# Recurrence: backward numerator states into SBUF and weighted on GpSimd, the division's correction on ScalarE

### Which function is being tuned?

```python
def _wkv_scan(w, k, v):
    def step(carry, kv):
        a, b, m = carry
        kt, vt = kv
        mm = jnp.maximum(m + w, kt)
        e1 = jnp.exp(m + w - mm)
        e2 = jnp.exp(kt - mm)
        return ((e1 * a + e2 * vt, e1 * b + e2, mm), (a, b, m))
...
mf, mb: running maxima forward and backward; af, ab: numerators; bf, bb: denominators
M = jnp.maximum(jnp.maximum(mf, mb), kk)          # kk = kt + u
ef, eb, ec = jnp.exp(mf - M), jnp.exp(mb - M), jnp.exp(kk - M)
y = (ef * af + eb * ab + ec * vt) / (ef * bf + eb * bb + ec)
```

### What does the change do?

The backward numerator scan writes into the SBUF buffer `parts_a` and no longer in place in PSUM. The backward half of the weighting is a new GpSimd instruction, `weighted_back`, at the end of GpSimd's round; VectorE weights the forward half alone. TensorE's numerator sums wait for both. The backward states stand at an offset of T, with a zero behind them, so that the exclusive states are read from T + 1. The subtraction of 2 moves from GpSimd to ScalarE (`correction`), between `mixes` and `gains`.

```diff
--- before.py
+++ after.py
@@ -142,7 +142,7 @@
         W2 = 2 * (T + 1)
         env = [carve(W2) for _ in range(2)]
         sbk = [carve(W2) for _ in range(2)]
-        parts_a = carve(2 * T)
+        parts_a = carve(2 * T + 1)
         decay = [carve(2 * T) for _ in range(2)]
         peak = [carve(T) for _ in range(2)]
         mix = [carve(3 * T) for _ in range(2)]
@@ -217,7 +217,8 @@
         decay_arg, gain_arg, mix_arg = sem("decay_arg"), sem("gain_arg"), sem("mix_arg")
         decay_exp, gain_exp, mix_exp = sem("decay_exp"), sem("gain_exp"), sem("mix_exp")
         gain_v_ready, sums_b_ready, sums_a_ready = sem("gain_v_ready"), sem("sums_b_ready"), sem("sums_a_ready")
-        edges_ready, den_parts, num_parts, own_num = (sem(n) for n in ("edges_ready", "den_parts", "num_parts", "own_num"))
+        edges_ready, den_parts, num_parts, num_back, own_num = (
+            sem(n) for n in ("edges_ready", "den_parts", "num_parts", "num_back", "own_num"))
         den_summed, num_summed, den_log, inverse_ready, den_scaled, y_scaled, minus_two, y_ready = (
             sem(n) for n in ("den_summed", "num_summed", "den_log", "inverse_ready", "den_scaled", "y_scaled", "minus_two", "y_ready"))
         ry_ready, attn_done, x2_ready, hx_ready = (sem(n) for n in ("ry_ready", "attn_done", "x2_ready", "hx_ready"))
@@ -410,6 +411,11 @@
             projection_schedule(projection_round)
 
 
+            def weighted_back(j, par):
+                pool.wait_ge(sums_a_ready, j + 1)
+                pool.wait_ge(mix_exp, j + 1)
+                nc.gpsimd.tensor_tensor(parts_a[:, T + 1:2 * T + 1], halves(mix[par])[:, 1], parts_a[:, T + 1:2 * T + 1], ALU.mult).then_inc(num_back, 1)
+
             def own(j, par):
                 at_least(pool, num_summed, j)
                 nc.gpsimd.tensor_tensor(own_part, halves(mix[par])[:, 2], slot(v_all, j), ALU.mult).then_inc(own_num, 1)
@@ -419,6 +425,7 @@
                 at_least(pool, sums_a_ready, j - 1)
                 nc.gpsimd.tensor_tensor(halves(decay[par]), excl(env[par]), incl(env[par]), ALU.subtract).then_inc(decay_arg, 1)
                 at_least(pool, num_parts, j - 1)
+                at_least(pool, num_back, j - 1)
                 at_least(pool, den_parts, j - 1)
                 pool.wait_ge(peak_ready, j + 1)
                 nc.gpsimd.tensor_tensor(halves(mix[par])[:, 0:2], excl(env[par]), twice(peak[par]), ALU.subtract).then_inc(mix_arg, 1)
@@ -432,9 +439,7 @@
                 nc.gpsimd.tensor_tensor(excl(sbk[par]), halves(mix[par])[:, 0:2], excl(sbk[par]), ALU.mult).then_inc(den_parts, 1)
 
             def divide(j):
-                pool.wait_ge(den_scaled, j + 1)
                 pool.wait_ge(y_scaled, j + 1)
-                nc.gpsimd.tensor_scalar(near_one, near_one, 2.0, None, ALU.subtract).then_inc(minus_two, 1)
                 pool.wait_ge(minus_two, j + 1)
                 nc.gpsimd.tensor_tensor(slot(k_all, j), near_one, y_near, ALU.mult).then_inc(y_ready, 1)
 
@@ -445,6 +450,7 @@
                 own(j, par)
                 if j:
                     divide(j - 1)
+                weighted_back(j, par)
 
             pool.wait_ge(k_stored, 2 + B + PAIRS)
             pool.wait_ge(v_stored, 2 + B + PAIRS)
@@ -656,9 +662,10 @@
             for buf, val in ((env[0], NEG), (env[1], NEG), (sbk[0], 0.0), (sbk[1], 0.0), (gain[0], 0.0), (gain[1], 0.0)):
                 V.memset(buf[:, 0:1], val).then_inc(edges_ready, 1)
                 V.memset(buf[:, 2 * T + 1:2 * T + 2], val).then_inc(edges_ready, 1)
+            V.memset(parts_a[:, 2 * T:2 * T + 1], 0.0).then_inc(edges_ready, 1)
             V.tensor_copy(rate_psum, rate[:, 0]).then_inc(edges_ready, 1)
             V.tensor_scalar(minus_id, id32[:], -1.0, None, ALU.mult).then_inc(edges_ready, 1)
-            dve.wait_ge(edges_ready, 14)
+            dve.wait_ge(edges_ready, 15)
 
             def maxima(j, par):
 
@@ -700,13 +707,14 @@
 
             def sums_a_back(j, par):
                 g = gain[par][:, B0:B0 + T][:, ::-1]
-                V.tensor_tensor_scan(g, halves(decay[par])[:, 1][:, ::-1], g, 0.0, ALU.mult, ALU.add).then_inc(sums_a_ready, 1)
+                at_least(dve, num_summed, j)
+                V.tensor_tensor_scan(parts_a[:, T:2 * T][:, ::-1], halves(decay[par])[:, 1][:, ::-1], g, 0.0, ALU.mult, ALU.add).then_inc(sums_a_ready, 1)
 
             def weighted(j, par):
                 dve.wait_ge(sums_a_ready, j + 1)
                 dve.wait_ge(mix_exp, j + 1)
                 at_least(dve, num_summed, j)
-                V.tensor_tensor(halves(parts_a), halves(mix[par])[:, 0:2], excl(gain[par]), ALU.mult).then_inc(num_parts, 1)
+                V.tensor_tensor(parts_a[:, 0:T], halves(mix[par])[:, 0], gain[par][:, 0:T], ALU.mult).then_inc(num_parts, 1)
 
             def finish(j, par):
 
@@ -998,6 +1006,10 @@
 
             projection_schedule(projection_round)
 
+            def correction(j):
+                act.wait_ge(den_scaled, j + 1)
+                A.activation(near_one, near_one, ACT.Copy, bias=-2.0).then_inc(minus_two, 1)
+
             def decays(j, par):
                 act.wait_ge(decay_arg, j + 1)
                 A.activation(decay[par], decay[par], ACT.Exp, bias=rate[:, 0, bass.ds(j, 1)]).then_inc(decay_exp, 1)
@@ -1028,6 +1040,9 @@
                     invert(j - 1, 1 - par)
                 if j + 1 < SLOTS:
                     mixes(j + 1, 1 - par)
+                if j:
+                    correction(j - 1)
+                if j + 1 < SLOTS:
                     gains(j + 1, 1 - par)
 
             act.wait_ge(k_stored, 2 + B + PAIRS)
@@ -1039,6 +1054,7 @@
             mixes(0, 0)
             wkv_schedule(wkv_round)
             invert(SLOTS - 1, (SLOTS - 1) % 2)
+            correction(SLOTS - 1)
 
 
             def relus(s):
@@ -1208,7 +1224,8 @@
                 pe.wait_ge(den_parts, j + 1)
                 summed(PIECES[0:2], par, excl(sbk[par]), mix[par][:, 2 * T:3 * T], den_summed)
                 pe.wait_ge(own_num, j + 1)
-                summed(PIECES[2:4], par, halves(parts_a), own_part, num_summed)
+                pe.wait_ge(num_back, j + 1)
+                summed(PIECES[2:4], par, _two(parts_a, 0, T + 1), own_part, num_summed)
 
             def wkv_round(j, par):
                 if j + 1 < SLOTS:
@@ -1232,7 +1249,7 @@
                         mm = pe.matmul(dst, ryb[:, cols], wo_w[:, 2 if s.half else 1], start=False, stop=True)
                 mm.then_inc(attn_done, 1)
 
-            pe.wait_ge(edges_ready, 14)
+            pe.wait_ge(edges_ready, 15)
             pe.wait_ge(k_stored, 2 + B + PAIRS)
             pe.wait_ge(v_stored, 2 + B + PAIRS)
             pe.wait_ge(r_stored, 2 + B + PAIRS)
```

### What does the profiler show before the change?

How to read it: one execution, slowest core, us unless ns; L and a number is a source line. 1 busy time by engine, 2 the same in 40 slices (tenths; PEclk the granted TensorE clock), 3 DMA queues, 4 the chain that set the end, 5 groups by cost and what they waited for, 6 DMA issues and landing times.

```text
span 530.3 us, 6885 instructions
## 1 busy us (share of the span) xinstructions
PE 433.3 (82%) x2435; PEld 322.3 (61%) x2435; DVE 423.2 (80%) x837; ACT 230.3 (43%) x333; POOL 290.8 (55%) x282
## 2 busy tenths in 40 slices
PE   5899997688788878788568559998989898989943
PEld 5654544466566656566437437858676867775912
DVE  5777955899999998988257756888989899899653
ACT  0256664533333434331132264456555555465522
POOL 2233511979898888894402434264847484646051
PEclk9999998779888979889759978999999998999975
DMA  8600000000000000000120001000000000100000
GB/s 334 190 0 1 0 2 1 0 0 1 1 0 1 1 0 0 1 0 0 48 110 1 1 0 31 2 7 1 31 1 32 1 30 2 32 0 31 1 30 30
DMA packets 10609, 12.66 MB, mean 24 GB/s; under 512 B 720, under 2 KB 9296, under 8 KB 10576
## 3 DMA queue, kind: packets, MB, share of 16 engines
q1 hardware_dynamic: 9712, 9.77, 5.7%
q10 hardware_dynamic: 864, 2.47, 1.2%
HBM read 8.99 MB, written 3.24 MB: 23 GB/s over the span
## 4 chain that ended last, share of the span: by engine, by line
PE 51%; DVE 29%; issue 10%; ACT 5%; POOL 4%; DMA 1%; ACTq 0%; POOLq 0%; DVEq 0%
PE psum L1137 14%; PE psum L1203 10%; PE psum L1277 7%; DVE arena L778 5%; PE psum L1194 5%; PE psum L1195 4%; DVE arena L804 3%; DVE arena L859 2%; DVE z L601 2%; PE psum L1131 2%; POOL rs L472 1%; PE psum L1281 1%; DVE hid L789 1%; DVE psum L703 1%; DVE arena L715 1%
## 5 line engine op out<-in xcount | busy, mean ns | idle before, releaser
L1277 PE MATMUL psum<-vf_w,arena 128*128 128x192 f32 x396 | 72.9, 335 | 11.8 <-DVE arena L783 9.8
L1277 PEld LDWEIGHTS psum<-vf_w,arena 128*128 128x128 f32 x396 | 65.7, 194 | 15.0 <-DVE arena L783 11.1
L1203 PE MATMUL psum<-arena,id 128*128 128x272 f32 (+1 forms) x240 | 61.3, 405 | 7.7 <-DVE arena L709 7.7
L1194 PE MATMUL psum<-k_all,id 128*128 128x272 f32 (+1 forms) x96 | 39.3, 500 | 29.7 <-DVE arena L715 25.9
L1203 PEld LDWEIGHTS psum<-arena,id 128*128 128x128 f32 x240 | 47.9, 201 | 17.4 <-DVE arena L709 8.5
L1059 ACT ACTIVATE arena<-psum,col,scale 128x512 f32<-128x512 f32 (+1 forms) x54 | 35.9, 745 | 37.6 <-PE psum L1306 37.2
L1048 ACT ACTIVATE arena<-psum,bias 128x512 f32<-128x512 f32 (+1 forms) x54 | 34.9, 652 | 32.9 <-PE psum L1137 32.9
L1194 PEld LDWEIGHTS psum<-k_all,id 128*128 128x128 f32 x96 | 22.8, 248 | 38.3 <-issue 33.8
L470 POOL TENSOR_SCALAR rs<-mv 128x4 f32<-128x4 f32 (+1 forms) x9 | 2.7, 304 | 74.3 <-DVE mv L797 74.3
L778 DVE TENSOR_TENSOR arena<-arena 128x512 f32<-128x512 f32 (+1 forms) x36 | 38.4, 1103 | 1.5 <-ACT arena L1048 1.4
L420 POOL TENSOR_TENSOR arena<-arena 128x1056 f32<-128x1056 f32 x12 | 23.4, 1948 | 27.8 <-DVE psum L674 27.8
(11 more groups left out here) (177 smaller groups left out, 1123.4 us busy)
## 6 DMA issues: line engine op xcount, KB each, us to landing
hid<-txt SPq DMA_DIRECT2D x8, 384.0 KB, 3.7
out<-hid SPq DMA_DIRECT2D x8, 384.0 KB, 2.6
arena<-kf_src ACTq DMA_DIRECT2D x1, 768.0 KB, 7.0
arena<-w SPq DMA_DIRECT2D x1, 768.0 KB, 6.8
arena<-rows SPq DMA_DIRECT2D x1, 672.0 KB, 5.8
arena<-attn_w ACTq DMA_DIRECT2D x1, 576.0 KB, 4.6
vf_w<-vf_src ACTq DMA_DIRECT2D x1, 576.0 KB, 9.4
arena<-tok_w SPq DMA_DIRECT2D x1, 576.0 KB, 11.2
```

The costliest lines, as they stand in the source:

```text
L1194: pe.matmul(gain[par][:, cols], id32[:], slot(k_all, j)[:, at:at + n], start=True, stop=False)
L1203: mm = pe.matmul(gain[par][:, cols], id32[:], part, start=i == 0, stop=i == 2)
L1277: pe.matmul(ps[:, 0:C], kf[:, g, cols], vf_w[:, g], start=g == 0, stop=g == G - 1)
```

### How fast was the old version?

| | us |
|---|---|
| time, median of 3 runs | 530.6 (529.87 to 532.18) |
| profiled execution, its own time | 532.1 |
| its span | 530.3 |
| busy in the span: PE, DVE, POOL, ACT | 433.3, 423.2, 290.8, 230.3 |
| busy from 180 to 200: PE, DVE, POOL, ACT | 16.36, 19.23, 17.76, 6.59 |
| granted clock of PE in 160-180, 180-200, 200-220 | 0.91, 0.83, 0.98 |

### What did the forecast say?

VectorE was taken to pace three rounds and a loop through TensorE and ScalarE the others. Gains of 1.7, 1.1 and 1.5 us make 4.3, less a little for TensorE's clock, about 4: 526.5 us, range 523.0 to 530.2.

### Faster or slower?

The kernel now needs 1.2% less time.

The kernel after takes 524.66 us (median of 5 runs, 523.72 to 525.15) against 531.05 us before (5 runs beside it, 529.87 to 532.18). The ratio is 0.9877, with a 95% interval of 0.9858 to 0.9896: faster by 6.4 us, or 1.2%. The profiled execution has a span of 521.8 us, 8.5 us less than before; the profiled executions are the slowest of the five before and the fastest of the five after, so the spans differ by more than the medians.

The account below looks back on a forecast made before the run.

Parts of the forecast that it names:

- TensorE's clock: In rounds where it falls to the lower level, argument matmuls end too late: 4.3 us of gain becomes about 4.
- VectorE's weighting falls from 1.25 to about 0.70 us, and the scan into SBUF costs the same: VectorE in each recurrence round: halved weighting saves 0.55 us, and the scan into SBUF should cost no more.
- The new wait for GpSimd's weighting costs nothing, as GpSimd ends no later: TensorE's numerator sums: backward part ready some 3.5 us after its scan began, while TensorE still has work; no cost.
- The tail loses 1.5 us: End of the recurrence: the bare 1.53 us subtraction moves to ScalarE, beside VectorE's second product, saving 1.5 us.
- The first and the last round start their sums earlier, 1.1 us together: First and last round: sums start right behind the shorter weighting, saving 1.1 us in all.
- The three VectorE-paced middle rounds give 1.7 us, less a little for the clock: Three rounds 12.5 us apart: TensorE's 3.37 us pauses exceed the needed 2.26, so each gives its whole 0.55 us.
- Rounds paced by TensorE's loop give nothing: The other rounds, mostly near 13.1 us, paced by TensorE, ScalarE's Ln and Exp and the product: nothing won.

### Why was the prediction right, and what it under-sized?

The forecast was 526.5 us, about 4 us less, in a range of 523.0 to 530.2. Measured were 524.66 us, 6.4 us less. The direction was right, and so was the mechanism but for TensorE's clock, which the forecast counted as a small loss and which came out as a part of the gain.

**The main cause is VectorE's shorter round: 0.55 us less weighting in each, which brings TensorE its work sooner.** With a 0.6 us instruction put back into each of VectorE's rounds, and all else of the change kept, the kernel took 530.1 us against 530.9 before: the gain was gone but for the tail (the stretch from the division's first product in the last round to TensorE's next work). By the profiles the 0.55 us do not pay in every round: they pay where VectorE paces, and where TensorE's matmuls then run at the higher clock.

- *VectorE's weighting falls from 1.25 to about 0.70 us, and the scan into SBUF costs the same.* Right: 0.70 us, and 1.24 us for the scan.
- *The new wait for GpSimd's weighting costs nothing, as GpSimd ends no later.* Right, but only because the subtraction leaves GpSimd. The backward part was ready 3.6 us after its scan began in six rounds and 4.4 us at most (the forecast had 3.5), and TensorE never waited for it. With the weighting moved and the subtraction left on GpSimd, the kernel took 531.0 us (ratio 1.0003): GpSimd was busy for 98% of the middle rounds, which were mostly 13.16 us long, and TensorE waited for the backward weighting (8.1 us in six waits). The subtraction's move, alone worth 1.7 us (529.25 us, ratio 0.9967), is what lets the other part pay. In that sense the change is worth more than its parts: 1.7 and 0 us alone, 6.4 us together.
- *The tail loses 1.5 us, as the subtraction lay bare there.* Right: 1.57 us in the two profiles, 1.58 us in the kernel with that move alone.
- *The first and the last round start their sums earlier, 1.1 us together.* The first sums do start 0.55 us sooner (TensorE's pause ahead of them is 4.54 us in place of 5.09), and the stretch up to the first product is 0.48 us shorter; but with only the subtraction moved it was 0.42 us shorter too, as these sums ran faster, so what the first round gave isn't clear of the spread between profiles. The last was mis-sized: 2.25 us and not 0.55. TensorE's pause ahead of the last sums fell from 2.64 to 2.08 us, and its granted clock was then 1.00, the higher level (2.4 GHz), in all of these sums, in place of 0.77: 16 of the 24 matmuls took 3.80 us in place of 5.49 us. Putting 0.6 us back in the last round alone brought the pause to 2.69 us, the sums to 5.49 us and the kernel from 524.66 to 527.17 us. In the profiles of all eight kernels, pauses of 2.64 to 2.70 us there (four kernels) went with 5.49 us, and pauses of 0.79 to 2.08 us (four kernels) with 3.80 us.
- *The three VectorE-paced middle rounds give 1.7 us, less a little for the clock.* The ten middle intervals gave 3.02 us: mis-sized, and the clock's part had the wrong sign. VectorE paced only two of them after (11.97 us in place of 12.53, 1.1 us together); the third became one of 13.08 us, and two that were 12.8 and 12.9 us are now 13.07 and 13.09, 1.1 us the other way. The gain came from intervals with a higher granted clock: the one of 14.33 us at 0.76 is gone (13.06 us at 0.87 in its place), and the tenth took 11.40 us at 1.00 in place of 13.09 at 0.87, together 3.0 us. The tenth alone proves nothing, though: it was 11.41 us also with only the subtraction moved and with VectorE's round long again, and there the ten sum to 129.9 us all the same, with two intervals of 14.3 or 14.4 us.

  What differs between the kernels is what follows TensorE's longer pauses. In the kernel before, in the one with only the subtraction moved and in the one with VectorE's round long again, each pause of 3.37 or 3.42 us was followed by an interval of 12.8 to 14.4 us (nine cases). In the kernel after and the one changed in its last round alone, each pause of 2.81 us was followed by one of 13.06 or 13.07 us (four cases). The ten intervals sum to 129.89 to 129.92 us in the first three kernels and to 126.90 us in these two, so this isn't the chance of a run. That the shorter pause is what raised the clock in the middle was not tested by itself, as it was for the last sums.
- *Rounds paced by TensorE's loop give nothing.* Right: seven of the ten middle intervals after are still 13.06 to 13.09 us, with parts of the argument matmuls at the lower clock (1.2 GHz). To see what these rounds would be at the higher clock, TensorE's pause was filled with spare matmuls; but the buffers moved for that slowed VectorE (555.8 us without the change and 549.46 us with it), so this stays open.

What both mis-sized terms share is the clock: a prediction that counts 0.55 us where TensorE comes out of a pause counts too little, if the burst behind the pause changes its level with it. The Trainium skill, "TensorE: Matmul & The Clock Gate", section "HAM oscillation — how this bites in real kernels", tells of a kernel that loses the clock again and again, each time in a long wait for a transfer behind a burst of matmuls. The last sums agree in kind: behind 2.69 us of pause 16 matmuls took 5.49 us, behind 2.08 us they took 3.80. But that page's rule goes by the length of the idle gap alone, and here the length alone does not decide: behind a pause of 2.26 us the granted clock was 1.00 over one interval of the kernel after (the 11.40 us) and 0.87 over others (13.08 us). What else decides stays open.

What is left: the medians differ by 6.4 us and the stretches of the two profiles that the change touches by 7.3 us, which is inside the interval of the ratio (5.5 to 7.5 us). The kernel with only the weighting moved had a short last interval too (10.28 us), and yet took 531.0 us; its runs lay further apart than others (529.0 to 534.1), and its profiled execution, the fastest, doesn't show what the median one did.

### What carries over to other kernels?

Work that goes to an engine with room needs that room counted: here GpSimd's instructions of a round sum to about 11.9 us, which leaves 0.6 us in a 12.5 us round, and a 1.3 us product fitted only because 1.5 us left it in the same change. When two parts of a change meet on one engine, try each alone before crediting either. And where TensorE stands idle for two or three microseconds ahead of a burst, price the end of the pause with the burst at both clock levels: a 0.6 us instruction cost 2.5 us.

### What did the hardware show beyond that?

VectorE and GpSimd can slow each other when all of a VectorE instruction's inputs lie in SBUF. With the peak buffer and the rates moved from PSUM to SBUF, `scalar_tensor_tensor` took 2.48 us in place of 0.77 and a scan 2.29 us in place of 1.23, beside GpSimd instructions that read SBUF. The three spare matmuls came with the same edit, but the kernel before, which has none, shows the same once: L674, with both inputs in SBUF, took 1.74 us beside GpSimd's L424 and 0.72 us in the middle rounds:

```profile
92.92 2.24 POOL L424 TENSOR_TENSOR arena<-arena 128x1056 f32<-128x1056 f32 x1
...
94.00 1.74 DVE L674 TENSOR_TENSOR psum<-arena 128x528 f32<-128x528 f32 x1
```

Not every such meeting costs VectorE time: in the filled kernel before the forward scan L669, with its inputs in SBUF too, kept its 1.25 us. The change itself made one such meeting, in the timeline of the kernel after, where GpSimd's new weighting falls on VectorE's gating products:

```profile
231.76 0.96 DVE L749 SCALAR_TENSOR_TENSOR arena<-r_all,k_all 128x512 f32<-128x512 f32 x1
...
232.13 1.76 POOL L417 TENSOR_TENSOR arena<-arena 128x528 f32<-128x528 f32 x1
...
232.65 1.78 DVE L752 SCALAR_TENSOR_TENSOR arena<-r_all,k_all 128x512 f32<-128x512 f32 x1
```

These two took 0.68 us each before, and L417 takes 1.30 us elsewhere; TensorE's loop paced this round, so it cost nothing. The Trainium skill's "GPSIMD Engine Reference", section "Key points", says that GpSimd shares its SBUF interfaces with VectorE and contends with VectorE instructions that have two SBUF inputs; the rows here agree, with 1.0 to 1.7 us more for the three instructions of 528 columns above and 0.3 and 1.1 us more for the two of 512.
